# A graph network's attention stage: another order of ScalarE's and VectorE's work within a tick

**Profiler page.** How to read it: one execution, slowest core, us unless ns; L and a number is a source line. 1 busy time by engine, 2 the same in 40 slices (tenths; PEclk the granted TensorE clock), 3 DMA queues, 4 the chain that set the end, 5 groups by cost and what they waited for, 6 DMA issues and landing times.

```text
span 5361.8 us, 93064 instructions
## 1 busy us (share of the span) xinstructions
PE 3462.2 (65%) x13532; PEld 2656.7 (50%) x13532; DVE 3083.7 (58%) x12796; ACT 2351.4 (44%) x6469; POOL 3646.7 (68%) x3549
## 2 busy tenths in 40 slices
PE   0999789999997888877777768888333311111111
PEld 0999777777776666644444436666222211111111
DVE  1566545555554777768777866666555544444443
ACT  0555455555554555544444444444455521111111
POOL 1777677777775777755555537666577767777777
PEclk9666656666665665678888976666555555555555
DMA  9677666666665777744344434444466633333332
GB/s 44 191 196 196 168 173 180 182 183 182 177 184 153 221 212 212 215 132 111 103 107 109 109 83 120 116 117 117 132 174 176 174 101 84 83 78 80 79 76 53
DMA packets 853502, 748.29 MB, mean 140 GB/s; under 512 B 418927, under 2 KB 788030, under 8 KB 853294
## 3 DMA queue, kind: packets, MB, share of 16 engines
q1 hardware_dynamic: 691918, 523.05, 36.5%
q0 software_dynamic: 119168, 166.62, 15.8%
q10 hardware_dynamic: 42336, 57.82, 3.0%
HBM read 442.39 MB, written 313.23 MB: 141 GB/s over the span
## 4 chain that ended last, share of the span: by engine, by line
POOL 29%; issue 27%; PE 27%; DVE 6%; DMA 3%; ACT 3%; SPq 2%; POOLq 2%; DVEq 1%; ACTq 0%
PE bank L340 10%; PE bank L346 10%; POOL deep_rows L718 8%; PE bank L328 8%; POOL src_rows L718 7%; POOL wide_rows L718 6%; POOL out_dram L724 5%; POOL node_t L724 3%; DVE cols L1457 2%; SPq L464 1%; DVE heads L1632 1%; ACT cols L1264 1%; POOLq L718 1%; ACT rows L412 1%; DMA node_t<-meta 1%
## 5 line engine op out<-in xcount | busy, mean ns | idle before, releaser
L718 POOL DMA_INDIRECT deep_rows<-x_t,srcs x1176 | 1243.6, 1057 | 759.2 <-DMA srcs<-source 367.6
L328 PE MATMUL bank<-ident,deep_rows 128*96 128x128 f32 x3136 | 728.4, 393 | 1268.6 <-DMA deep_rows<-mean_t,srcs 857.8
L328 PEld LDWEIGHTS bank<-ident,deep_rows 128*96 128x96 f32 x3136 | 551.7, 187 | 1425.8 <-DMA deep_rows<-mean_t,srcs 672.1
L412 ACT ACTIVATE rows<-rows,ln_s 128x96 f32<-128x96 f32 x1960 | 753.5, 455 | 896.0 <-DVE ln_s L397 874.6
L1457 DVE TENSOR_TENSOR_SCAN cols<-flag,cols,bank 96x512 f32<-96x512 bf16 x485 | 615.9, 1270 | 759.6 <-PE bank L328 722.2
L340 PEld LDWEIGHTS bank<-L_gnn_W,cols 96*128 96x128 f32 (+1 forms) x3136 | 755.1, 328 | 332.6 <-ACT cols L1264 158.3
L340 PE MATMUL bank<-L_gnn_W,cols 96*128 96x96 f32 (+1 forms) x3136 | 812.8, 433 | 150.3 <-DVE cols L1457 75.5
L340 PE MATMUL bank<-L_gnn_W_loop,cols 97*128 97x96 f32 x2352 | 584.0, 415 | 1.5 <-ACT cols L1104 0.8
L340 PEld LDWEIGHTS bank<-L_gnn_W_loop,cols 97*128 97x128 f32 x2352 | 576.9, 330 | 5.0 <-ACT cols L1104 1.2
L718 POOL DMA_INDIRECT deep_rows<-h_t,srcs x392 | 420.2, 1072 | 199.1 <-issue 125.4
L724 POOL DMA_INDIRECT node_t<-meta x392 | 386.2, 985 | 235.6 <-DMA meta<-meta_t 120.8
(11 more groups left out here) (152 smaller groups left out, 5221.6 us busy)
## 6 DMA issues: line engine op xcount, KB each, us to landing
deep_rows<-x_t SPq DMA_DIRECT2D x490, 192.0 KB
x_t<-rows SPq DMA_DIRECT2D x294, 192.0 KB, 3.1
node_t<-wide_rows SPq DMA_DIRECT2D x98, 388.0 KB
h_t<-rows SPq DMA_DIRECT2D x196, 192.0 KB
x_t<-rows ACTq DMA_DIRECT2D x196, 192.0 KB, 2.3
flag<-flags_b SPq DMA_DIRECT2D x294, 96.0 KB
flag<-flags_f SPq DMA_DIRECT2D x196, 96.0 KB
x_own<-wide_rows SPq DMA_DIRECT2D x98, 192.0 KB, 2.9
```

Of the source, the lines that this page charges most:

```text
L328: last = pe.transpose(lanes(psum[bank][0:D, :])[:, :, t], rows[:, t, :], ident[:, :])
L412: last = act.activation(result[:, t, :], y[:, t, :], ACT.Identity, bias=sc[:, st.s2, 6, t:t + 1], scale=sc[:, st.s2, 5, t:t + 1])
L718: pool.indirect_dma_start(out=tile, out_offset=None, in_=table, in_offset=bass.IndirectOffsetOnAxis(ap=index, axis=0), bounds_check=table. ...
```

**Timings so far.**

- time, median of 3 runs: 5371.96 us (5353.2 to 5374.19)
- the profiled execution's own time: 5363.39 us
- its span: 5361.8 us
- mean granted TensorE clock: 0.638
- second score multiplies (L1632), 98 in all, first and last start: 2352.8 and 3160.5 us
- busy of 100 us from 2800 us on: PE 74.11, DVE 80.92, ACT 49.84, POOL 53.96 us

**Task.**

```python
def attention(x, src, dst, edge_attr):          # 8 heads of 12
    Q, K, V = x @ Wq + bq, x @ Wk + bk, x @ Wv + bv
    E = edge_attr @ We + be
    score = K[src] * Q[dst] / sqrt(12) * E
    score = exp(clip(score.sum(-1), -5, 5))     # one per head
    wV = segment_sum(V[src] * score, dst)
    Z = segment_sum(score, dst)
    return wV / (Z + 1e-6)

x = layernorm(x + attention(x, src, dst, edge_attr))
```

**Change tried.** In stage D, ScalarE's root moves from `at(5)`, between the copy and the keeping of z, to `at(6)`, at the head of the tick behind the store; its scaling moves from behind the exponentials to the end of the tick. On VectorE the four Newton steps move from between scan, reciprocal and first score multiply to between the first score multiply, the division, the second score multiply and the residual add.

```diff
--- before.py
+++ after.py
@@ -1213,6 +1213,8 @@
             def phase_d(at):
                 if st := at(7):
                     store(st, sd["x2_stored"], sd["ln1_act"], flat(x2[:, st.s2]), x2_t, NG - 1 - st.g)
+                if st := at(6):
+                    ln_root(act, sd, 1, st)
                 if st := at(3):
                     act.wait_ge(*sd["sum_done"].of(st))
                     if old := st.back(2):
@@ -1222,23 +1224,21 @@
                     act.wait_ge(*sd["exped"].of(st, 1))
                     act.activation(ex_c[0:DZ, st.s2], ex_c[0:DZ, st.s2], ACT.Exp, bias=five[0:DZ, 1:2])\
                         .then_inc(sd["exped"].sem, 1)
-                if st := at(6):
-                    if old := st.back(2):
-                        act.wait_ge(*sd["x2_stored"].of(old))
-                    ln_apply_act(act, sd, 1, st, y_r[:, st.s2], x2[:, st.s2])
                 if st := at(0):
                     act.wait_ge(*sd["src_turned"].of(st))
                     if old := st.back(DEPTH):
                         act.wait_ge(*sd["v_done"].of(old))
                     act.activation(xs_c[0:D, st.s], psum[0][0:D, :], ACT.Copy).then_inc(sd["src_cols"].sem, 1)
-                if st := at(5):
-                    ln_root(act, sd, 1, st)
                 if st := at(4):
                     act.wait_ge(*sd["y_turned"].of(st))
                     if old := st.back(2):
                         act.wait_ge(*sd["divided"].of(old))
                     act.activation(z_r[:, st.s2, 0], attn_rows(6)[:, :, D:DZ], ACT.Copy, bias=1e-6)\
                         .then_inc(sd["z_kept"].sem, 1)
+                if st := at(6):
+                    if old := st.back(2):
+                        act.wait_ge(*sd["x2_stored"].of(old))
+                    ln_apply_act(act, sd, 1, st, y_r[:, st.s2], x2[:, st.s2])
 
             ticks(act, NG, 7, phase_d)
 
@@ -1592,8 +1592,6 @@
             def phase_d(at):
                 norm, last, sums, score, fill = at(6), at(5), at(3), at(2), at(1)
                 q = sd["divided"]
-                if st := norm:
-                    ln_newton(dve, sd, 1, st, 0)
                 if st := fill:
 
                     dve.wait_ge(*sd["meta_in"].of(st))
@@ -1602,13 +1600,9 @@
                     if old:
                         dve.wait_ge(*sd["q_done"].of(old))
                     scan(sd, st, "filled", xf_c, lambda q: q.s, psum[1][0:D, :], True, old and sd["y_turned"].of(old))
-                if st := norm:
-                    ln_newton(dve, sd, 1, st, 1)
                 if st := last:
                     dve.wait_ge(*sd["z_kept"].of(st))
                     dve.reciprocal(z_r[:, st.s2, 1], z_r[:, st.s2, 0]).then_inc(q.sem, 1)
-                if st := norm:
-                    ln_newton(dve, sd, 1, st, 2)
                 if st := score:
                     dve.wait_ge(*sd["edge_in"].of(st))
                     dve.wait_ge(*sd["k_done"].of(st))
@@ -1617,7 +1611,7 @@
                     dve.tensor_tensor(sc_c[0:D, st.s2], psum[2][0:D, :], e_c[0:D, st.s], ALU.mult)\
                         .then_inc(sd["score"].sem, 1)
                 if st := norm:
-                    ln_newton(dve, sd, 1, st, 3)
+                    ln_newton(dve, sd, 1, st, 0)
                 if st := last:
                     dve.wait_ge(*q.of(st, 1))
                     if old := st.back(2):
@@ -1626,14 +1620,20 @@
                                       attn_rows(6)[:, :, 0:D].rearrange("p t (h c) -> p t h c", c=HD),
                                       z_r[:, st.s2, 1].unsqueeze(3).to_broadcast([P, T, HEADS, HD]), ALU.mult)\
                         .then_inc(q.sem, 1)
+                if st := norm:
+                    ln_newton(dve, sd, 1, st, 1)
                 if st := score:
                     dve.wait_ge(*sd["score"].of(st, 1))
                     dve.wait_ge(*sd["q_done"].of(st))
                     dve.tensor_tensor(sc_c[0:D, st.s2], sc_c[0:D, st.s2], psum[3][0:D, :], ALU.mult)\
                         .then_inc(sd["score"].sem, 1)
+                if st := norm:
+                    ln_newton(dve, sd, 1, st, 2)
                 if st := last:
                     dve.wait_ge(*q.of(st, 2))
                     dve.tensor_tensor(y_r[:, st.s2], y_r[:, st.s2], rows_of(7), ALU.add).then_inc(q.sem, 1)
+                if st := norm:
+                    ln_newton(dve, sd, 1, st, 3)
                 if st := sums:
                     dve.wait_ge(*sd["exped"].of(st))
                     dve.wait_ge(*sd["v_done"].of(st))
```

**Predicted.** The prediction took the attention stage as bound by a chain through TensorE, VectorE and ScalarE, not by throughput. Some 0.5 us more per tick over 98 ticks, about 50 us, gave a forecast of 5425 us, between 5375 and 5462.

**After the run.** Slower: a run takes 2.0% more time than it did.

The changed kernel took 5476.6 us (median, 5464.3 to 5479.51), the kernel before 5372.03 us beside it: a ratio of 1.0198 (95% interval 1.0171 to 1.0226), 104.6 us more. The profiled execution's span is 5474.6 us, 112.8 us more than before. The second score multiply, now on L1628, shows where: its 98 runs start between 2349.3 and 3270.8 us, 921.5 us for 97 ticks or 9.50 us each, where before it was 807.7 us or 8.33 us. So the whole loss lies in stage D.

The account below looks back on a forecast made before the run.

Parts of the forecast that it names:

- the direction: Whole kernel: slower than before, with a chance of 0.73 for slower by over 0.5%.
- The chain: Attention stage: the second score multiply still waits for the root, now through scalings, store, first Newton step and division.
- The term of the chain: Attention stage, each tick: the score multiply starts at about 2811.55 instead of 2811.07, some 0.5 us later.
- The store's issue and the restart behind it: ScalarE between scalings and next root: store's issue 0.45 us, restart behind it estimated at 0.15 us.
- From the first Newton step to the score multiply: VectorE: 0.54 us from a Newton step to the score multiply, plus about 0.1 for another Newton step between.
- the chain behind it is unchanged, so 98 ticks cost about 50 us: Attention stage after the score multiply: nothing else lengthens, so some 0.5 us per tick costs about 50 us.
- a similar loss: Ticks at the lower clock: TensorE's part is longer, but the same ScalarE tail hangs on it, costing about as much.
- The other side: ScalarE's store holds up little, root in time: some 80 us saved, about 5290 us; chance 0.12 for faster by over 0.5%.

**Why the direction was right and the size half of what was measured.**

**The main cause.** The kernel became 104.6 us slower because ScalarE's four scalings and the store that waits for them were put between the keeping of z (the sums by which the result is divided) and the next inverse root, on the one chain that closes every tick of the attention stage. With the scalings alone put back behind the exponentials, and all else as changed, the kernel took 5288.97 us against 5348.96 for the kernel before, measured beside it. Of the loss some 55 us are the longer chain itself and some 50 us are TensorE's clock, which fell while its wait in each tick grew: with 8 products that nothing reads added in TensorE's wait in both kernels, the clock stayed up and the difference was 54.8 us.

**The chain was right.** The prediction followed TensorE's key and query products and its turns (transposes), ScalarE's keeping of z, scalings, store and root, and VectorE's first Newton step and second score multiply, and said that VectorE's second score multiply waits for the root by another way than before. The trace after shows just this order, and VectorE idle for 0.94 us before the Newton step. VectorE works through its list in order, so a Newton step that comes early in the list holds up the division and the score multiply, which don't need it. The Trainium skill, page "TensorE: Matmul & The Clock Gate", section "Architectural detail: the array is 16× 32×32, not 1× 128×128", has the queues of ScalarE and VectorE as strictly first in, first out; the trace agrees, with these 0.94 us.

**The term of the chain was a little small.** Predicted were about 0.5 us a tick. At the full clock a tick went from 7.68 to 8.31 us, 0.63 us; from z's end to the score multiply it went from 2.88 to 3.57. The store's issue and the restart behind it, taken at 0.60, were 0.73 from the end of the scalings to Ln, the first instruction of the root: 0.61 for the store, taken at 0.45, and 0.12 for the restart, an estimate of 0.15 for which no row was named. From the first Newton step to the score multiply passed 0.75, not 0.64. Over 97 ticks 0.63 us would be 61 us; the two kernels with TensorE's wait filled differ by 54.8, and their ticks at the start of the stage by less, 7.8 against 7.5 us. With the chain alone the changed kernel would have taken about 5427 us (an estimate, 5372 + 55), next to the forecast of 5425.

**The step that failed** is "the chain behind it is unchanged, so 98 ticks cost about 50 us". It was a sum over ticks at the full clock, with "a similar loss" at the lower one. So it took the share of the ticks at the lower clock for fixed and put what a change of that share costs at nothing; it cost some 50 us. That share is not fixed. TensorE's wait per tick grew from 2.1 to 2.8 us, the granted clock of the stage fell from 0.89 to 0.84, and the stretch from key products to last turn, which lies on the chain, grew from 4.59 to 5.20 us on average. Most ticks after the change take 9.6 to 10.1 us, where about half of those before took 7.7 to 7.8. With TensorE's wait filled no tick of the changed kernel's steady part was longer than 8.43 us. The Trainium skill, page "TensorE: Matmul & The Clock Gate", section "What's actually happening", puts it so: "the default state is throttled, and activity releases the throttle". The runs agree: 8 products a tick that nobody reads took the granted clock of the stage from 0.84 to 1.00 and the changed kernel from a ratio of 1.0198 to one of 0.9975.

**The other side** was drawn as a root that is ready in time because the store costs little, for 5290 us. The store cost somewhat more than it was taken for. What makes the root ready in time is another place for the scalings, and the kernel with that, at 5288.97 us, was 60 us faster than the kernel before beside it; that this is close to the 5290 is chance. The prediction had overlooked a wait that limits this: the fill scan, with which VectorE begins its tick, writes a slot from which TensorE's last turn has just read an older group, so it cannot start before that turn ends, and it waited 110 us for it between 2400 and 3100 us in the kernel with the scalings put back.

**What to carry to other kernels.**

When a step is moved to the end of an engine's list, ask what stands first in the next tick: a step that is long and not urgent, put behind the last wait of one tick and ahead of an urgent short one of the next, becomes part of the chain, here 1.54 us of scalings and a store ahead of a root of 0.5. Where TensorE lies on the closing chain, don't price a longer wait of TensorE by the wait alone: here as much again was lost because the next products ran at the lower clock. Whether clock and chain both took part can be told by filling the wait with products that nothing reads, in both kernels: here that left 54.8 us of the 104.6.

**What the hardware showed that was not expected.**

Products that are not needed make this kernel faster. With 8 of the identity with itself in each tick, in a wait of TensorE that was 2.3 us at the longest, the kernel before went from 5348.96 to 5281.04 us, and its granted clock in the middle of the stage from 0.89 to 1.00.

The lower clock also comes in long stretches. In the kernel with the scalings put back, ticks of 7.22 us, with about every fifth one at 8.65, give way for nine ticks in a row to ticks of 10.2 us. The busy times of most of that stretch:

```profile
2880.00:2960.00 80.00, 66.88 (x195) 36.74 (x194) 52.26 (x159) 32.97 (x80) 31.94 (x32) 0.69 0.32 90
```

TensorE is busy for 84% of this stretch (66.88 / 80), more than the 75% of the kernel before (523.92 / 700), and yet at a mean clock of 0.69 in place of 0.89: its work takes longer at the lower clock and so fills more of the time. TensorE's wait for the score multiply was shorter in that kernel than in the kernel before, 1.7 us a tick against 2.1, so the length of this wait alone doesn't settle the clock. What began and ended the stretch stays open. That kernel's times, from 5273.1 to 5319.39 us, lay further apart than those of the two with the wait filled; whether such stretches are the reason is not shown.
